# Router logits in fp32, the contraction blocks in four column groups of TensorE

### What does this kernel compute?

```python
base = einsum('btd,od->bto', x, W)
logits = einsum('btd,ed->bte', x, Wr)             # 512 features, 8 experts, fp32
logits = logits + one_hot(language_ids) * 5.0
topw, topi = top_k(logits, 2)
gates = sum(one_hot(topi) * softmax(topw)[..., None], axis=-2)
h = einsum('btd,erd->bter', x, A)
out = base + 2.0 * einsum('bter,bte,eor->bto', h, gates, B)
x = x + out
```

### What does the change do?

The router is no longer split. Its eight columns for each of the four feature blocks are copied into blocks of 32 columns that were set to zero, the other operand is the unsplit fp32 activation, and feature block k writes rows 32k to 32k+31 of the bank from its own 32 columns of the array. A product with a 128x8 operand of ones and zeros (made from the identity) then transposes the logits and adds the four parts. The logits are copied from 128 rows in place of 16.

```diff
-        router = few("router", KD * 2 * E, F32R)
-        logits_t = t_own[0:2 * E, :]
+        router = few("router", KD * PR)
+        sum_parts = few("sum_parts", E)
+        logits_t = t_own
...
-        routerv = router.rearrange("p (k c e) -> p k c e", k=KD, c=2)
+        routerv = router.rearrange("p (k c e) -> p k c e", k=KD, c=4)
...
             def logits(h):
                 for k in range(KD):
-                    for c in range(2):
-                        last = nc.tensor.matmul(bank[h][0:2 * E, :], router[:, k * 2 * E:(k + 1) * 2 * E],
-                                                x_split[h][:, c, k, :], start=k == 0 and c == 0,
-                                                stop=k == KD - 1 and c == 1, skip_group_check=True)
+                    last = nc.tensor.matmul(bank[h][quad(k), :], router[:, k * PR:(k + 1) * PR], x_sum[:, k, half(h)],
+                                            start=True, stop=True, skip_group_check=True, tile_position=(0, k * PR))
                 last.then_inc(logits_summed, 1)
...
             def transpose_logits(h):
+                pe.wait_ge(parts_summed, 1)
                 pe.wait_ge(logits_copied, h + 1)
                 for i in range(HB):
-                    last = nc.tensor.transpose(bank[h][:, i * 2 * E:(i + 1) * 2 * E], logits_t[:, i * P:(i + 1) * P],
-                                               ident[0:2 * E, 0:2 * E])
+                    last = nc.tensor.matmul(bank[h][:, i * E:(i + 1) * E], logits_t[:, i * P:(i + 1) * P], sum_parts,
+                                            start=i == 0, stop=i == HB - 1, skip_group_check=True)
                 last.then_inc(logits_done, 1)
...
-                nc.scalar.activation(logits_t, bank[h][0:2 * E, :], ACT.Copy).then_inc(logits_copied, 1)
+                nc.scalar.activation(logits_t, bank[h][:], ACT.Copy).then_inc(logits_copied, 1)
...
-                    hi(routerv[:, :, 0, :], router_raw).then_inc(router_hi, 1)
+                    sc.wait_ge(router_zero, 1)
+                    nc.scalar.activation(routerv[:, :, 0, :], router_raw, ACT.Copy).then_inc(router_placed, 1)
...
             def ranks(h):
-                lgp = bank[h][:, 0:HB * 2 * E].rearrange("p (i n) -> p i n", i=HB)
+                summed_ = bank[h][:, 0:HB * E].rearrange("p (i e) -> p i e", i=HB)
                 ve.wait_ge(logits_done, h + 1)
-                link(v.tensor_copy(lg_part, lgp[:, :, E:2 * E]))
-                link(v.tensor_tensor(lg_rest, lgp[:, :, 0:E], lg_part, ALU.add))
-                link(v.tensor_tensor(lg, lg_rest, lang_bias[:, HB * h:HB * (h + 1), :], ALU.add))
+                link(v.tensor_tensor(lg, summed_, lang_bias[:, HB * h:HB * (h + 1), :], ALU.add))
...
             v.memset(warm.bitcast(F32), 0.0).then_inc(warm_ready, 1)
+            v.memset(router, 0.0).then_inc(router_zero, 1)
...
-                if k == 1:
-                    ve.wait_ge(router_hi, 1)
-                    lo(routerv[:, :, 1, :], router_raw, routerv[:, :, 0, :]).then_inc(router_lo, 1)
...
             for k in range(KD):
                 split_x0(1, k)
+            ve.wait_ge(const_in, 16)
+            of_block = ident.rearrange("p (k n) -> p n k", k=KD)
+            v.tensor_reduce(sum_parts, of_block[:, 0:E, :], AX_X, ALU.add).then_inc(parts_summed, 1)
```

More of the change, by code:

```diff
@@ L167, in per_token @@
             return few(name, HB).rearrange("p (i e) -> p i e", i=HB)
-        lg_part, lg, lg_rest = experts("lg_part"), experts("lg"), experts("lg_rest")
+        lg, lg_rest = experts("lg"), experts("lg_rest")
         is_max, first, second, gates = experts("is_max"), experts("first"), experts("second"), experts("gates")
@@ L206, in build @@
             sem(n) for n in ("gates_t_done", "gates_t_copied", "h_done", "hg_done", "hg_hi", "hg_lo"))
-        warm_ready, router_hi, router_lo = sem("warm_ready"), sem("router_hi"), sem("router_lo")
+        warm_ready, router_zero, router_placed, parts_summed = (
+            sem(n) for n in ("warm_ready", "router_zero", "router_placed", "parts_summed"))
         step = sem("step")
@@ L508, in _ @@
                     pe.wait_ge(x0_lo, KD)
-                    pe.wait_ge(router_lo, 1)
+                    pe.wait_ge(router_placed, 1)
                     logits(0)
                 elif k == 2:
-                    pe.wait_ge(const_in, 16)
                     transpose_logits(0)
```

### Where does the old version spend its time?

The page is one execution under the profiler, slowest core; times in us unless marked ns, Lnnn a source line. Parts: engine busy times, 40 slices in busy tenths (PEclk is TensorE's granted clock), DMA queues, the critical chain, the costliest instruction groups (busy, mean ns, idle before and its releaser), DMA issues.

```text
span 282.9 us, 4213 instructions
## 1 busy us (share of the span) xinstructions
PE 272.7 (96%) x1333; PEld 226.6 (80%) x1333; DVE 211.0 (75%) x298; ACT 135.7 (48%) x201; POOL 149.8 (53%) x230
## 2 busy tenths in 40 slices
PE   5999999999999998999999999999999999999993
PEld 4776888888888877888888888888888888888881
DVE  2785897787999699998876887858559459655372
ACT  4753253436379463745555555535275345333232
POOL 0144798276200898798659443308799653444200
PEclk9999999999999999999999999999999999999998
DMA  6965842842025024455334333005962321424003
GB/s 159 391 199 160 204 120 79 222 130 73 2 70 167 0 76 109 139 160 148 92 94 127 112 85 116 3 0 134 240 185 76 111 77 37 111 62 162 0 0 148
DMA packets 18815, 32.41 MB, mean 115 GB/s; under 512 B 5354, under 2 KB 7018, under 8 KB 18410
## 3 DMA queue, kind: packets, MB, share of 16 engines
q1 hardware_dynamic: 17898, 30.65, 37.5%
q0 software_dynamic: 896, 1.51, 2.2%
HBM read 29.53 MB, written 4.85 MB: 121 GB/s over the span
## 4 chain that ended last, share of the span: by engine, by line
PE 57%; DVE 1%; ACT 0%; DVEq 0%; issue 0%
PE bank L425 16%; PE bank L424 16%; PE bank L426 16%; PE bank L436 4%; PE bank L443 4%; DVE x_sum L1147 1%; PE bank L804 1%; DVE xc L1076 0%; ACT xc L821 0%; PE bank L775 0%; PE bank L770 0%; PE bank L810 0%; DVEq L69 0%
## 5 line engine op out<-in xcount | busy, mean ns | idle before, releaser
L1516 POOL TENSOR_TENSOR s<-s,s 128x512 f32<-128x512 f32 x11 | 16.7, 1517 | 50.5 <-ACT s L925 50.5
L1442 POOL TENSOR_TENSOR wraw<-wraw 128x256 f32<-128x256 f32 x33 | 35.5, 1091 | 0.9
L424 PE MATMUL bank<-actv,dns 128*128 128x512 f32 x88 | 34.5, 392 | 0.0
L425 PE MATMUL bank<-actv,dns 128*128 128x512 f32 x88 | 34.5, 392 | 0.0
L426 PE MATMUL bank<-actv,dns 128*128 128x512 f32 x88 | 34.2, 389 | 0.0
L1076 DVE TENSOR_TENSOR dns<-dn_raw,dns 128x512 fp32r<-128x512 f32 x22 | 15.8, 720 | 21.0 <-ACT dns L821 20.9
L821 ACT ACTIVATE dns<-dn_raw 128x512 fp32r<-128x512 f32 x22 | 13.8, 628 | 29.9 <-PE bank L426 22.6
L1076 DVE TENSOR_TENSOR ws<-wraw,ws 128x1792 fp32r<-128x1792 f32 x11 | 24.7, 2247 | 2.3 <-ACT ws L821 2.3
L1490 POOL CAST adn<-adn_raw 128x64 fp32r<-128x64 f32 x22 | 8.9, 403 | 25.4 <-PE bank L436 25.4
L821 ACT ACTIVATE ws<-wraw 128x1792 fp32r<-128x1792 f32 x11 | 18.7, 1697 | 4.9 <-POOL wraw L1442 3.2
L1492 POOL CAST adn<-adn_raw 128x64 fp32r<-128x64 f32 x44 | 20.9, 502 | 0.0
(11 more groups left out here) (189 smaller groups left out, 758.7 us busy)
## 6 DMA issues: line engine op xcount, KB each, us to landing
wraw<-in_w SPq DMA_DIRECT2D x22, 256.0 KB, 2.9
gs_raw<-b_tiles SPq DMA_DIRECT2D x44, 128.0 KB, 2.7
dn_raw<-in_w SPq DMA_DIRECT2D x22, 256.0 KB, 2.7
x_sum<-in_xt SPq DMA_DIRECT2D x8, 256.0 KB, 6.6
out_t<-x_sum SPq DMA_DIRECT2D x8, 256.0 KB, 2.4
b_tiles<-in_l2b SPq DMA_DIRECT2D x8, 176.0 KB
w_raw<-in_w SPq DMA_DIRECT2D x4, 256.0 KB, 6.5
w_raw<-in_w SPq DMA_DIRECT2D x1, 1024.0 KB, 8.9
```

The source lines that it names most:

```text
L424: nc.tensor.matmul(psum, w_hi_, x_hi_, start=start, stop=False, skip_group_check=True)
L425: nc.tensor.matmul(psum, w_hi_, x_lo_, start=False, stop=False, skip_group_check=True)
L1442: return nc.gpsimd.tensor_tensor(out_, a, b, ALU.subtract)
L1516: nc.gpsimd.tensor_tensor(s5, s5, s7, ALU.add).then_inc(s57_done, 1)
```

### What were the times without the change?

| | before |
|---|---|
| median of 3 runs | 284.32 us (284.14 to 286.2) |
| profiled execution, time | 284.6 us |
| profiled execution, span | 282.9 us |
| TensorE (PE) busy | 272.7 us, 96% of the span |
| TensorE weight loads (PEld) busy | 226.6 us, 80% |
| VectorE (DVE) busy | 211.0 us, 75% |
| ScalarE (ACT) busy | 135.7 us, 48% |
| GpSimd (POOL) busy | 149.8 us, 53% |

### What was predicted before the run?

TensorE was taken to bound the kernel around the change; the logits' 1.6 us would go into a wait, the summing products add 0.4 us, and partial overlap something more: 284.8 us predicted, range 283.8 to 287.6.

### Did it help?

About level: a run takes 0.38% more time than it did.

| | before | after |
|---|---|---|
| median of 19 runs | 284.25 us (283.2 to 286.2) | 285.54 us (284.4 to 287.32) |
| ratio to before | | 1.0038 (95% interval 1.002 to 1.0055) |
| profiled execution: time, span | 284.6, 282.9 us | 285.54, 283.1 us |
| time outside the span, profiled execution | 1.7 us | 2.44 us |

The changed kernel is slower by 0.38%, 1.1 us by this ratio. The profiled spans differ by 0.2 us only, so most of the difference between these two executions lies where the page does not look. The row "time outside the span" is the device time of an execution less the span of its profile.

What follows compares the result with a forecast made beforehand.

Steps and rivals of the forecast that it cites:

- the column groups overlap: Router logits on TensorE: four fp32 column blocks side by side, 1.0 to 1.2 us a half, about 0.8 us less.
- the saved time is lost in a wait: Before the second half's transpose: TensorE arrives earlier but waits longer for ScalarE's copy, so the 1.6 us is not gained.
- the summing products take 0.2 us each: Second half's four fp32 products that sum and transpose: maybe 0.2 us each against 0.34 us now in all, +0.4 us.
- VectorE's saving: VectorE, off the path: two short operations and a subtraction saved in each half; no time given.
- this was the whole sum: Whole kernel: +0.4 us from the summing products, and something for blocks that overlap only in part.
- What is left is the four products that sum and transpose: TensorE, second half, from 28.02 us: only these products add time, +0.4 us; the first half's surplus falls into the wait.
- products that run one after another: Strongest way past 1%: four products in sequence, 3.6 us a half, about 288 us; slower by over 1% had chance 0.19.

### Why was the prediction right, and what its sum left out?

The changed kernel took 1.1 us more by the ratio of 1.0038. Most of the loss is two costs for which the prediction's sum had no term: more time behind the last instruction, and runs in which TensorE's clock fell. In the means of the measured runs, +1.17 us, they are about 0.34 us (2.05 us outside the span, where the kernel before spent 1.71 in later runs) and 0.51 us (6 of 19 runs with a low clock); 0.32 us is left for the products and waits that the prediction reckoned with. When the changed kernel was run again beside the kernel before, the three parts of +1.58 us were 0.73, 0.61 and 0.24 us. So the two together, the main cause, are 0.85 of 1.17 us and 1.34 of 1.58 us.

**The time behind the last instruction.** TensorE's program grew by eight products (1341 matmul records, 1333 before), and a 16 KB instruction fetch now comes after the last output transfer. The kernel before, with nine more products put into its warm-up, showed the same fetch, and four of its nine runs stood at 2.43 to 2.74 us outside the span, where the kernel before never passed 1.97; its ratio was 1.0023. The changed kernel with plain transposes in place of the summing products is as short as the kernel before, has no such fetch and never passed 1.95 us. In one profile, where this fetch landed ahead of the other one behind the outputs, the time outside the span was 1.69 us, as without it.

**That the column groups overlap: right.** It was forecast that a half's logits would take 1.0 to 1.2 us in place of 1.93, about 0.8 us less. They took 1.00 us, and with the longer pause ahead of them 0.76 us was saved in the second half. An fp32 product is two records of 0.60 us, and all eight end 1.07 us after the first began. The Trainium skill, "TensorEngine Tiling (Array Packing)", Key Properties, says that different tiles can execute LdWeights and Matmul in parallel; by that rule, the trace agrees. The Trainium skill's "FP8 and Floating Point Precision", TensorE Precision Notes, puts true FP32 at four passes through the array; the trace agrees as far as it can tell, since four products side by side take 1.00 us, about four times the 0.23 us between two ordinary products.

**That the saved time is lost in a wait: right, with a second chain behind it.** The forecast tied the copy of the second half's logits to a gathered load. In one profile of the changed kernel that load came late (24.52 us) and TensorE waited 1.34 us. In the other it came early (23.14 us), and the wait still grew, from 0.40 us to 0.83, since the copy also stands behind TensorE's transpose of the gates and the steps of ScalarE and VectorE that follow it. With the copy moved ahead in ScalarE's order the changed kernel came to 0.9993 of the kernel before. The same move in the kernel before gave nothing (0.9996), so TensorE's shorter logits are worth something only once the copy gives them room.

**That the summing products take 0.2 us each: right, and partly luck,** as the forecast took the 0.2 us from no row. The four took 0.88 us where the transposes took 0.34. Forecast was +0.4 us in the second half; it is +0.54. In the first half they take 0.81 us (17.37 to 18.18) against 0.35. With plain transposes and the sum on VectorE, the stretch from the first logits to the experts' products was 15.03 us, not 16.00. VectorE's saving was misread in a detail without effect: one subtraction went in all, not one in each half, and a memset and a reduction came. Its busy time fell from 211.0 to 207.2 us.

**That this was the whole sum: wrong.** The step that failed is "What is left is the four products that sum and transpose". It stopped at TensorE's rows. Inside the span at full clock it was good: +0.24 to +0.32 us against the +0.4 forecast. It had no term for the length of the program and none for the clock.

**The clock.** The changed kernel had a granted clock under 0.995 in 6 of the 19 measured runs and in 4 of 12 when it was run again. The runs speak for both together, the light column-group products and a wait behind them: with the old products and a wait of 0.81 us it was 0 of 11, with the new products and no wait 0 of 12, with the new products and a wait of 1.43 us 3 of 4, and with plain transposes and a wait of 0.83 us 3 of 12. The groups are small, and old products with a wait of 1.3 us, as the changed kernel had in one profile, were not tried. Nor is it certain in any one run: in that profile the clock stayed at 1.00. With the wait of 1.43 us the profile shows the clock at half for some 3.4 us, from 1.6 us after the wait's end. That the same happens in the changed kernel itself is argued from the clocks and spans of those runs; no profile of it fell on one. The Trainium skill, "TensorE: Matmul & The Clock Gate", What's actually happening, says that the default state is throttled and activity releases the throttle, with two states, 1.2 and 2.4 GHz; the 0.50 and 1.00 of this trace agree.

The forecast was +0.5 us and the outcome more than twice that. The range, 283.8 to 287.6 us, was wide enough to hold the missing parts only because it was drawn for another one, products that run one after another, which did not come. That it held them is luck.

### What carries over to other kernels?

When TensorE's own work is shortened in one place, look at once for the copy that its next step waits for, and move that copy together with the change: here the same change was 0.4 to 0.6% slower without the move and level with it. Compare the time outside the span and each run's clock as well as the span: 0.3 to 0.7 us of this loss stood behind the last instruction, where no page shows it. Counting instructions is worth a thought at the end of a long program, as eight more were enough for one more fetch.

### What did the runs show of the hardware?

- The instruction fetches of queue q8 are 16 KB each, ten of them in the span. An eleventh, landing after the outputs, went with up to 2.84 us outside the span, where kernels without it spent 1.61 to 1.97 us, though not in every run (11 of 12 over 2.1 us in one series of the changed kernel, 8 of 19 over 2.0 in the other, 4 of 9 over 2.4 in the kernel with the longer warm-up). In the profiles the time went with when it landed: 1.6 to 2.2 us after the end of the span for 2.14 to 2.69 us outside, 0.8 to 1.0 us after it for 1.69.
- Four fp32 products of 512 columns in four column groups take 1.00 us from the first to the next ordinary product, and 0.32 us pass from the last ordinary product's start to the first of them, where 0.23 is usual. The Trainium skill, "TensorEngine Tiling (Array Packing)", Key Properties, says that changing the tiling mode drains TensorE; these 0.09 us fit it, but a switch was not measured by itself. The 0.33 us before the second ordinary product are no sign of it, as the summing products, which use the whole array, leave 0.32 behind them as well (18.18 to 18.50).
- An fp32 product with 8 columns and a stationary operand of 128x128 takes 0.20 to 0.22 us (0.81 and 0.88 for four), a transpose of 16 rows 0.09 (0.34 for four), one of 128 rows 0.09 to 0.10 (0.36 and 0.39 for four): the small output does not make it cheap.
- The row of the granted clock can miss a slow stretch at the start. In the profiled execution with the longer warm-up the products from 8.6 to 13.3 us were issued every 0.43 us, the distance that stood beside a granted clock of 0.50 in the kernel with the wait of 1.43 us, but the clock reads 1.00 there and 0.996 in the mean:

```profile
10.00:12.00 2.00, 2.00 (x6) 1.52 (x5) 1.38 (x3) 1.51 (x4) 0.00 (x0) 1.00 1.06 405
```

Its span is 285.8 us, while the median of its kernel is 282.3. One profile alone would have told a wrong story, and so would the clock alone: the distance between products shows it.
